# A transformer layer on eight cores: the second group's output tail is batched, moved to VectorE and placed inside the next unit

### What is the reference?

```python
x = x + _layernorm(attn(_layernorm(x), Wq, bq, Wk, bk, Wv, bv, Wo, bo))
x = x + _layernorm(ffn(_layernorm(x), w_gate, w_up, w_down))

def attn(x, ...):                      # x [32, 2048, 1024], 16 heads of 64
    Q, K, V = x @ Wq + bq, x @ Wk + bk, x @ Wv + bv
    # head h keeps the positions h % 4, h % 4 + 4, ... of each segment of 512
    scores = einsum('bnshd,bnshd->bnsh', Qs, Ks) * hd ** -0.5
    attn = softmax(scores, axis=2)[..., None] * Vs
    return out @ Wo + bo               # out: attn scattered back, zero elsewhere

def ffn(x, w_gate, w_up, w_down):      # hidden 3072, int32 weights / 127
    h = silu(x @ wg.T) * (x @ wu.T)
    return h @ wd.T
```

### What does the change do?

Both tails become one function, `emit_grp_tail`. It makes the statistics of all four tiles first and one scale for the four, then normalises tile after tile; the residual addition goes from GpSimd to VectorE, and its consumers wait on VectorE's counter. The first group's tail stays in its place. The second group's tail is kept back and recorded in the next unit, behind the query and key products of `rr` = 0 and ahead of the normalisation of tiles 2 and 3; in the last unit it comes at the end. `stats` and `bn_sb` grow for the batch, and `emit_batch_rstd` takes the places of its columns.

```diff
+        def emit_store(u, j, js4):
...
+            P.wait("scalar", vc, M[("resid4", j)])
+            P.op("scalar", lambda s, b=b_l, n=n, rr=rr, js4=js4: s.dma_start(
+                out=out_d[b, n * 512 + rr:(n + 1) * 512:4, :],
+                in_=ostg[:, D * js4:D * js4 + D]), dos[js4], 16)
...
+        def emit_grp_tail(u, grp):
+            nu = n_units
+            for ji in range(4):
+                P.wait("vector", vc, M[("yevac", ji)])
+                P.op("vector", lambda v, ji=ji: v.bn_stats(
+                    bn_sb[:, 12 * ji:12 * ji + 6], y_sb[:, D * ji:D * ji + 512]))
+                P.op("vector", lambda v, ji=ji: v.bn_stats(
+                    bn_sb[:, 12 * ji + 6:12 * ji + 12],
+                    y_sb[:, D * ji + 512:D * ji + 1024]), vc)
+            P.wait("vector", vc)
+            P.wait("vector", ac, M.get(("ln4tail",), 0))
+            for ji in range(4):
+                P.op("vector", lambda v, ji=ji: v.bn_aggr(
+                    stats[:, MV4 + 2 * ji:MV4 + 2 * ji + 2],
+                    bn_sb[:, 12 * ji:12 * ji + 12]), vc)
+            rv = emit_batch_rstd(MV4, 0, 4, lt0=LT4, rs0=RS4, nm0=NM4)
+            for ji in range(4):
+                j = 4 * grp + ji
+                jsl = j % 2
+                js4 = j % 3
+                P.wait("scalar", vc, rv)
+                P.wait("scalar", vc, M.get(("r4t", jsl), 0))
+                P.wait("scalar", vc, M.get(("resid2", 6 + jsl), 0))
+                P.op("scalar", lambda s, ji=ji, jsl=jsl: s.activation(
+                    t_sb[:, D * jsl:D * jsl + D], y_sb[:, D * ji:D * ji + D],
+                    AF.Identity, bias=stats[:, NM4 + ji:NM4 + ji + 1],
+                    scale=stats[:, RS4 + ji:RS4 + ji + 1]), ac)
+                M[("ln4apply", j)] = ac.n
+                P.wait("vector", ac, M[("ln4apply", j)])
+                P.wait("vector", vc, M[("resid2", j)])
+                if js4 in ost_war:
+                    P.wait("vector", ost_war[js4][0], ost_war[js4][1])
+                P.op("vector", lambda v, j=j, jsl=jsl, js4=js4: v.tensor_tensor(
+                    ostg[:, D * js4:D * js4 + D], t_sb[:, D * jsl:D * jsl + D],
+                    x_tm[:, D * j:D * j + D], ALU.add), vc)
+                M[("resid4", j)] = vc.n
+                M[("r4t", jsl)] = vc.n
+                if u + 1 < nu:
+                    emit_xload(u + 1, j, (vc, M[("resid4", j)]))
+                if ji > 0:
+                    emit_store(u, j - 1, (j - 1) % 3)
+            M[("ln4tail",)] = ac.n
+            emit_store(u, 4 * grp + 3, (4 * grp + 3) % 3)
+            if u + 1 < nu and grp == 0:
+                for ji in range(4):
+                    emit_ln1_stats(ji)
+                M[("rst1a", u + 1)] = emit_batch_rstd(MV, 0, 4)
...
                 emit_qk_mm(0)
+                if tail_pending[0] is not None:
+                    tail_pending[0]()
+                    tail_pending[0] = None
                 load_wqk(2)
...
-                        P.op("gpsimd", lambda g, j=j, jsl=jsl, js4=js4: g.tensor_tensor(
-                            ostg[:, D * js4:D * js4 + D], t_sb[:, D * jsl:D * jsl + D],
-                            x_tm[:, D * j:D * j + D], ALU.add), gc)
...
+                    if grp == 0:
+                        emit_grp_tail(u, 0)
+                    else:
+                        tail_pending[0] = lambda u=u: emit_grp_tail(u, 1)
```

More of the change, by code:

```diff
@@ L33 @@
 LT1 = 64
+LT4 = 72
+RS4 = 76
+NM4 = 80
+MV4 = 84
 def MV2P(p):
@@ L132, in build_nc @@
         ostg = E(nc.sbuf_tensor("ostg", [128, 3 * D], F32))
-        stats = E(nc.sbuf_tensor("stats", [128, 72], F32))
-        bn_sb = E(nc.sbuf_tensor("bn_sb", [128, 24], F32))
+        stats = E(nc.sbuf_tensor("stats", [128, 92], F32))
+        bn_sb = E(nc.sbuf_tensor("bn_sb", [128, 48], F32))
         bn2_sb = E(nc.sbuf_tensor("bn2_sb", [128, 12], F32))
@@ L191, in emit_ln1_stats, with emit_batch_rstd @@
                 stats[:, MV + 2 * j:MV + 2 * j + 2], bn2_sb[:, 0:12]), vc)
-        def emit_batch_rstd(src_off, lo, hi):
+        def emit_batch_rstd(src_off, lo, hi, lt0=LT1, rs0=RST, nm0=NMR):
             w = hi - lo
             P.wait("scalar", vc)
-            P.op("scalar", lambda s, so=src_off, lo=lo, hi=hi, w=w: s.activation(
-                stats[:, LT1 + lo:LT1 + lo + w],
+            P.op("scalar", lambda s, so=src_off, lo=lo, hi=hi, w=w, lt0=lt0: s.activation(
+                stats[:, lt0 + lo:lt0 + lo + w],
                 stats[:, so + 2 * lo + 1:so + 2 * hi:2],
@@ L200, in emit_batch_rstd @@
             P.wait("scalar", ac)
-            P.op("scalar", lambda s, lo=lo, w=w: s.activation(
-                stats[:, RST + lo:RST + lo + w], stats[:, LT1 + lo:LT1 + lo + w],
+            P.op("scalar", lambda s, lo=lo, w=w, lt0=lt0, rs0=rs0: s.activation(
+                stats[:, rs0 + lo:rs0 + lo + w], stats[:, lt0 + lo:lt0 + lo + w],
                 AF.Exp, scale=-0.5), ac)
             P.wait("vector", ac)
-            P.op("vector", lambda v, so=src_off, lo=lo, hi=hi, w=w: v.scalar_tensor_tensor(
-                stats[:, NMR + lo:NMR + lo + w], stats[:, so + 2 * lo:so + 2 * hi:2],
-                -1.0, stats[:, RST + lo:RST + lo + w], ALU.mult, ALU.mult), vc)
+            P.op("vector", lambda v, so=src_off, lo=lo, hi=hi, w=w, rs0=rs0, nm0=nm0: v.scalar_tensor_tensor(
+                stats[:, nm0 + lo:nm0 + lo + w], stats[:, so + 2 * lo:so + 2 * hi:2],
+                -1.0, stats[:, rs0 + lo:rs0 + lo + w], ALU.mult, ALU.mult), vc)
             return vc.n
@@ L235, in emit_xhat_tile @@
             M[("xhtile", j)] = vc.n
+        def emit_store(u, j, js4):
+            rr, nrel = j // 2, j % 2
+            b_l, n = u // 2, 2 * (u % 2) + nrel
+            P.wait("scalar", vc, M[("resid4", j)])
+            P.op("scalar", lambda s, b=b_l, n=n, rr=rr, js4=js4: s.dma_start(
+                out=out_d[b, n * 512 + rr:(n + 1) * 512:4, :],
+                in_=ostg[:, D * js4:D * js4 + D]), dos[js4], 16)
+            M[("ostore", u * 8 + j)] = dos[js4].n
+            ost_war[js4] = (dos[js4], dos[js4].n)
@@ L347, in build_nc @@
         ost_war = {}
+        tail_pending = [None]
         M[("ptr_evac", 0)] = vc.n
@@ L734, in build_nc @@
                       for i in range(4)]
[L735 to L745, removed]
                 for grp in range(2):
@@ L779, in build_nc @@
                         P.wait("vector", tc, dn_done_t)
-                        P.wait("vector", ac, M.get(("ln4apply", 4 * (grp - 1) + ji), 0))
+                        P.wait("vector", ac,
+                               M.get(("ln4apply", (4 * grp - 4 + ji) % 8), 0))
                         P.op("vector", lambda v, ji=ji, pd=pd: v.tensor_copy(
```

### What did one profiled run look like?

How to read it: one execution, slowest core, us unless ns; L and a number is a source line. 1 busy time by engine, 2 the same in 40 slices (tenths; PEclk the granted TensorE clock), 3 DMA queues, 4 the chain that set the end, 5 groups by cost and what they waited for, 6 DMA issues and landing times.

```text
span 3874.7 us, 36331 instructions; the slowest of 8 cores (3842.2 to 3874.7 us)
## 1 busy us (share of the span) xinstructions
PE 2727.5 (70%) x12867; PEld 1284.4 (33%) x12867; DVE 1101.4 (28%) x1908; ACT 831.8 (21%) x1569; POOL 270.5 (7%) x245
## 2 busy tenths in 40 slices
PE   0223589945995589945995589845996579855996
PEld 0122234322442234322442234322442234322442
DVE  1111421244114321244114321234113432234113
ACT  0000421033102421133102421133112321123111
POOL 1110000110002000110002000110002000110001
PEclk9999689966997689966997689966998689966998
DMA  7887112531236112530236112440226212440223
GB/s 166 165 160 171 54 50 71 167 121 38 77 96 198 55 45 76 158 130 33 76 98 201 55 44 77 150 139 27 79 93 198 65 39 82 136 152 28 71 87 125
DMA packets 197136, 392.50 MB, mean 101 GB/s; under 512 B 42808, under 2 KB 55120, under 8 KB 192352
## 3 DMA queue, kind: packets, MB, share of 16 engines
q1 hardware_dynamic: 156608, 295.76, 24.2%
q0 software_dynamic: 31136, 60.88, 8.2%
q10 hardware_dynamic: 9216, 33.56, 2.2%
HBM read 356.57 MB, written 60.82 MB: 108 GB/s over the span
## 4 chain that ended last, share of the span: by engine, by line
PE 61%; DVE 14%; DMA 10%; ACT 9%; issue 5%; POOL 1%; DVEq 0%; ACTq 0%; SPq 0%; POOLq 0%
PE pg L691 17%; PE pu L697 17%; PE pd L768 16%; DMA ring_d<-scr_d 3%; PE pkv L402 2%; PE pq L402 2%; ACT xh_tm L215 2%; PE ptr L224 2%; DVE x_tm L448 2%; ACT t_sb L653 2%; DMA xhB<-wg 2%; DMA xhB<-wu 2%; PE pao L604 1%; DVE y_sb L781 1%; DMA scr_d<-h_sb 1%
## 5 line engine op out<-in xcount | busy, mean ns | idle before, releaser
L691 PE MATMUL pg<-xhB,ring_g 128*128 128x512 bf16 x3072 | 761.4, 393 | 7.5 <-DVE xhB L231 7.5
L768 PE MATMUL pd<-ring_d,h_sb 128*128 128x512 bf16 x3072 | 698.2, 389 | 76.1 <-DMA ring_d<-scr_d 37.7
L697 PE MATMUL pu<-xhB,ring_u 128*128 128x512 bf16 x3072 | 726.1, 379 | 0.0
L713 DVE TENSOR_TENSOR h_sb<-silu_sb,pu 128x512 bf16<-128x512 bf16 x384 | 263.9, 687 | 1096.7 <-ACT silu_sb L708 1096.7
L708 ACT ACTIVATE silu_sb<-pg 128x512 bf16<-128x512 f32 x384 | 229.3, 597 | 1132.7 <-PE pu L697 1132.6
L768 PEld LDWEIGHTS pd<-ring_d,h_sb 128*128 128x128 bf16 x3072 | 302.2, 100 | 472.1 <-issue 138.5
L691 PEld LDWEIGHTS pg<-xhB,ring_g 128*128 128x128 bf16 x3072 | 308.7, 101 | 392.4 <-issue 52.4
L697 PEld LDWEIGHTS pu<-xhB,ring_u 128*128 128x128 bf16 x3072 | 301.6, 98 | 366.7 <-issue 8.1
L224 PE MATMUL ptr<-identb,xh_tm 128*128 128x128 bf16 x1024 | 106.1, 269 | 437.1 <-ACT xh_tm L215 433.2
L829 POOL TENSOR_TENSOR ostg<-t_sb,x_tm 128x1024 f32<-128x1024 f32 x64 | 149.4, 2334 | 2537.0 <-DVE bn_sb L796 2214.7
L402 PE MATMUL pkv<-xhB,qkvo 128*128 128x256 bf16 x1024 | 184.7, 357 | 76.2 <-ACT k_sb L480 71.4
(11 more groups left out here) (78 smaller groups left out, 1418.1 us busy)
## 6 DMA issues: line engine op xcount, KB each, us to landing
ring_d<-scr_d SPq DMA_DIRECT2D x384, 256.0 KB, 2.6
ring_g<-scr_g SPq DMA_DIRECT2D x192, 256.0 KB, 2.8
ring_u<-scr_u SPq DMA_DIRECT2D x192, 256.0 KB, 3.2
x_tm<-x POOLq DMA_DIRECT2D x64, 512.0 KB, 7.4
qkvo<-scr_q SPq DMA_DIRECT2D x32, 1024.0 KB, 5.5
qkvo<-scr_q SPq DMA_DIRECT2D x64, 512.0 KB, 6.6
out<-ostg ACTq DMA_DIRECT2D x64, 512.0 KB, 3.7
scr_q<-qkvo SPq DMA_DIRECT2D x4, 2048.0 KB, 7.5
```

The lines of the kernel that those rows point to most:

```text
L691: P.op("tensor", lambda t, slot=slot, gsl=gsl, nt=nt, kcc=kcc, pg=pg: t.matmul(pg[:, 512 * gsl:512 * gsl + 512], ring_g[:, D * slot + 128 ...
L697: P.op("tensor", lambda t, slot=slot, gsl=gsl, nt=nt, kcc=kcc, pu=pu: t.matmul(pu[:, 512 * gsl:512 * gsl + 512], ring_u[:, D * slot + 128 ...
L713: P.op("vector", lambda v, gsl=gsl, ssl=ssl, hc=hc, nt=nt, pu=pu: v.tensor_mul(h_sb[:, D * hc + 512 * nt:D * hc + 512 * nt + 512], silu_sb ...
L768: P.op("tensor", lambda t, ji=ji, j=j, hf=hf, kcc=kcc, slot=slot, pd=pd: t.matmul(pd[ji][:, 512 * hf:512 * hf + 512], h_sb[:, D * kcc + 12 ...
```

### What were the times without the change?

| | |
|---|---|
| median of 3 runs | 3878.3 us (3873.21 to 4008.12) |
| profiled execution, its own time | 3876.21 us |
| profiled execution, span of the slowest core | 3874.7 us (others from 3842.2) |
| PE busy | 2727.5 us (70% of the span) |
| DVE busy | 1101.4 us (28%) |
| ACT busy | 831.8 us (21%) |
| POOL busy | 270.5 us (7%) |
| chain that ended last | PE 61%, DVE 14%, DMA 10%, ACT 9%, issue 5%, POOL 1% |

### Did it help?

Change in run time: -1.8%.

The changed kernel takes 3807.74 us (median of 10 runs) against 3880.01 us before (10 runs): the ratio is 0.9821, with a 95% interval of 0.981 to 0.9832. It is 1.8% faster, inside the predicted range. The profiled execution took 3806.99 us, and its slowest core spans 3805.4 us.

The account below looks back on a forecast made before the run. The prediction took the seam between units as the limit, where TensorE waits for the serial tail. Saving 7 to 8 us at seven seams, some 53, plus perhaps 4 at the end, it forecast 3820 us, range 3785 to 3855.

Parts of the forecast that it names:

- The step that was mis-sized: In the tail at each seam between units: about 4 us of waiting for a staging buffer.
- The other terms: Seam path: casts 4.6 us, aggregation 6, later normalisations 2.4, input statistics 6.8, their scale 0.8, among others.
- the predicted seam of 35 to 36 us: From the end of the down matmuls to the next unit's query eviction: 35 to 36 us, against 43.
- 7 to 8: Saving in us at each of seven seams between units, from the tail no longer delaying first normalised tiles and products.
- 53: Total saving in us over the seven seams, at 7 to 8 each.
- The step that failed: First group's tail, beside matmuls: gives nothing by itself; its reloads come closer together but move the same bytes.
- The rival: Store and reload bursts starve down weights, doubling 8 us lost in seven units; late reloads eat seam gain: 3935 us.
- The end: At the very end of the kernel, batching saves perhaps 4 us.

### Why was the prediction right, and where it was off?

**The main cause** is the place of the second group's tail. Put behind the next unit's query and key products, it no longer holds back the first two normalisations, their transposes and these products. With the old tail moved and nothing else changed, the kernel took 3833.12 us against 3883.02 (ratio 0.9872, 0.9849 to 0.9895). That is 1.28% faster, of the 1.79% that the whole change gives. With the batched tail left in its old place it took 3858.62 us (0.9941, 0.9922 to 0.996). At a seam between two units, what follows the tail's last addition up to the query eviction was about 20 us in both kernels with the tail in its old place, and about 12.3 us in all four with it moved. That 7.7 us is the work that went beside the tail. In one seam, normalisations, products and copies took 11.8 us behind the tail before the change, and 4.3 after. Part of these 4.3 us need not stand behind the tail either: the next two normalisations had their inputs ready, but ScalarE's queue first issues the tail's last store, which waits for the fourth addition, and they start 0.5 us after this addition in all four kernels with the tail moved. No run issued that store from another engine.

**The shorter tail** was the second part, and it lies on the same path. The statistics of four tiles in a row, one scale for the four and the addition on VectorE cut the tail's end from 23.25 to 17.96 us after the first cast when nothing else was changed. With the move it ends at 20.73: two copies stand ahead of it (24.38 against 23.25 with the old tail moved), and stores hold its fourth staging buffer. Batching needs the faster engine. With the additions back on GpSimd, but batched and moved, the tail ended at 26.53 us and the kernel took 3867.22 us (ratio 0.995). So leaving VectorE out costs about as much as leaving the move out (0.9941), but that is no third gain: batched on GpSimd, the tail is slower than the old one, so batching and the engine count as one.

**The step that was mis-sized** is the wait for a staging buffer. The prediction counted about 4 us at every seam; it was 1.6 in the mean of seven seams on eight cores, and 4.71 at the longest. The other terms held. In one seam, four additions and their normalisations aside, the casts took 4.62 us, statistics and aggregation 5.7, the scale 0.9, the two later normalisations 2.4, the four input statistics 6.7. So the predicted seam of 35 to 36 us was right for a seam with the long wait (36.4), and 33.1 in the mean. The wait comes with the move: with the batched tail in its old place it was 0.1 us. There the store of the tail's first tile, which frees the buffer, landed after 2.9 us in the mean; moved, it leaves 3.0 us behind a 1 MB load of query and key weights and lands after 4.5. With the old tail it landed after 3.0 us in the old place and after 7.6 when moved, 0.7 us behind this load. That the load delays the store is likely; no run moved the load. The mean of 33.1, against 43.3 before, saves 10.2 us a seam instead of 7 to 8, or 71.3 over seven seams and not 53.

**The step that failed** put the first group's tail at nothing: it overlaps matmuls, and its reloads move the same bytes. The second group's matmuls, beside which it runs, became longer by 9.8 us in all (413.6 to 423.4 us over eight units, mean of the cores), and TensorE's waits for down weights grew by 10.7 (29.2 to 39.9). Both kernels with the old tail beside these matmuls stay lower (413.6, and 408.8 with the old tail moved) than both with the batched one on VectorE (423.4, and 432.6 with the second tail in its old place). One store was overlooked: the old code kept tile 3's store back until the second group's tail, the new one sends it at once, so 512 KB more fall into these matmuls in each unit. With that store alone held back, 7.0 of the 9.8 us came back, the waits for weights fell to 34.2, and the seams lost 15.5 for it (231.9 to 247.4). The kernel took 3821.33 us against 3807.74, so the early store is the better bargain. How much of the 9.8 us is this store's stays open, as the two kernels with the same tail beside these matmuls differ by 9.2 us; why they do (432.6, cores from 417.6 to 447.9) stays open too.

**Luck** had a part in the number. The seams gave 18 us more than the 53 counted, and the second group took 9.8 that the sum did not hold. The two errors partly cancel, and the forecast of 3820 us lies 12 from the measured 3807.74.

**The rival** of the prediction, in which bursts starve the down weights and late reloads eat the seam's gain (3935 us), had a real mechanism and the wrong size. In one seam reloads landed after 6.4 to 10.4 us and not 5.2 to 6.4, but in 44 of 56 seams VectorE was not yet there when they did; in the other 12 it waited, 1.72 us at most and 0.13 in the mean of all. The down weights were starved by 10.7 us in all, where the rival counted with 56.

**The end** came as said: batching was to save about 4 us there, and 35.4 became 30.6 us; with the old tail moved it stayed at 35.4. But it is batching and VectorE together: batched with the additions on GpSimd, the end took 34.0.

### What carries over to other kernels?

Where engines take work in program order, one stage's tail that the next stage doesn't need yet can be recorded behind the next stage's first products; what it gains is the work that can then run beside it (here 7.7 us of a seam of 43.3), even though the tail itself gets no shorter. Before a chain of small steps is batched, look at what followed each step at once: a batch delays the first result (here the first addition, from 10.1 to 13.7 us after the first cast), and here it paid only with fast steps behind it (1.2 us an addition on VectorE, against starts 3.5 us apart on GpSimd). And count each store and reload by the stage in which it now leaves, and by the loads that it meets there: here a tail that sent its transfers faster, and one store earlier, left the matmuls beside it waiting longer for their weights.

### What did the runs show of the hardware?

While GpSimd adds two SBUF tiles, VectorE's small operation on two SBUF inputs waits for it. In the kernel with the old tail moved it took 0.16 us alone; started at 1227.90 beside an addition that ran from 1227.02 to 1229.36, it lasted 1.48, to 1229.38. An aggregation, which reads one tile, kept its 0.21 us beside another addition (1231.23, within 1230.99 to 1233.32). The Trainium skill, page "SBUF — State Buffer", section "SBUF: two separate sides", says that the two engines share a port pair which an instruction holds alone to its end, and that a VectorE operation with two SBUF inputs needs it against a GpSimd operation that reads SBUF; the trace agrees.

The addition of 128x1024 f32 took 2.33 us on GpSimd and 1.23 on VectorE, a ratio of 1.9. The Trainium skill, page "GPSIMD Engine Reference", section "Elementwise — side-by-side cycle accounting", gives 1.96 for an f32 add of twice the length; the trace agrees.

Stores and reloads of 512 KB land later when more of them leave close together. With both tails in their old places, a store landed after 3.7 us (median) when tiles came about 4 us apart and after 8.5 with the batched tail, whose additions came 1.1 to 2 us apart; a reload after 7.4 and 10.4. The pace is not all of it: with the old tail moved and its pace kept, a store took 6.1 us. The Trainium skill, page "DMA: Bandwidth & Descriptors", section "Issuing engines are not separate DMA queues", says that transfers issued by different engines run on the same 16 DMA engines and interleave. The landing times fit that; the price here was a staging buffer that came free up to 4.71 us late.
